# Key projection in whole thirds of 500 columns in every second chunk

### Which function is being tuned?

```python
k = context @ Wk.T            # (16, 1500, 128), plus a bias in layer 0
v = context @ Wv.T
scores = einsum('bhqd,bhkd->bhqk', q, k)     # scaled
attn = softmax(scores + mask, axis=-1)
out = einsum('bhqk,bhkd->bhqd', attn, v)
x = x + tanh(gate) * out
x = x + tanh(gate2) * experts(x)
```

### What was edited?

A new function `k_third` does the projection of 500 columns in one matmul. It is called in chunks 6, 8 and 10, and chunks 7, 9 and 11 have no projection. Its waits are those of the first half before, and ScalarE's copies stay in chunks 7, 9 and 11.

```diff
+            def k_third(pe, b, th, dst, free):
+
+                if th == 0:
+                    pe.wait_ge(s[f"ctx_in{b % NX}"], ctx_count(b))
+                pe.wait_ge(*free)
+                nc.tensor.matmul(dst[:, 0:TK], w_k[L][:, :], ctx_sb[:, b % NX, TK * th:TK * th + TK],
+                                 start=True, stop=True).then_inc(s["k_made"], 1)
+
...
-                if c >= 6 and b + 3 < B:
+                if c in (6, 8, 10) and b + 3 < B:
                     th = (c - 6) // 2
-                    k_proj(pe, b + 3, th, c % 2, aux, (s["v_copied"], v_count(b + 2)) if b and th == 0
+                    k_third(pe, b + 3, th, aux, (s["v_copied"], v_count(b + 2)) if b and th == 0
                            else (s["k_f_ready"], k_count(b + 3, th)))
```

### What did one profiled run look like?

How to read it: one execution, slowest core, us unless ns; L and a number is a source line. 1 busy time by engine, 2 the same in 40 slices (tenths; PEclk the granted TensorE clock), 3 DMA queues, 4 the chain that set the end, 5 groups by cost and what they waited for, 6 DMA issues and landing times. The chain is left out here.

```text
span 1096.7 us, 36329 instructions
## 1 busy us (share of the span) xinstructions
PE 958.5 (87%) x15724; PEld 608.7 (56%) x15724; DVE 644.1 (59%) x893; ACT 598.0 (55%) x862; POOL 376.1 (34%) x513
## 2 busy tenths in 40 slices
PE   4269999999999986799955899999999998729997
PEld 3135666666666655555532466666666665624553
DVE  5756666666666665344436666666666666263443
ACT  5255666666666664454421566666666666404443
POOL 5545545554455400330000554455445540010000
PEclk8577999999999998899985999999999999958999
DMA  9885766666656522642604366456645640012221
GB/s 221 193 239 141 196 169 182 173 184 185 185 162 198 151 62 78 159 110 81 147 9 125 104 159 154 128 126 165 149 134 131 161 124 17 4 38 71 82 72 43
DMA packets 116883, 142.94 MB, mean 130 GB/s; under 512 B 20129, under 2 KB 104906, under 8 KB 116275
## 3 DMA queue, kind: packets, MB, share of 16 engines
q1 hardware_dynamic: 114754, 139.83, 48.0%
q10 hardware_dynamic: 1344, 0.58, 0.3%
q0 software_dynamic: 624, 0.17, 0.2%
HBM read 62.93 MB, written 0.67 MB: 58 GB/s over the span
## 5 line engine op out<-in xcount | busy, mean ns | idle before, releaser
L612 DVE TENSOR_REDUCE mx<-ring 120x2 f32<-120x1000 f32 x372 | 446.3, 1200 | 240.2 <-PE ring L384 240.2
L592 ACT ACTIVATE e_sb<-wide 128x896 f32<-128x896 f32 (+1 forms) x384 | 352.2, 918 | 236.1 <-PE wide L418 204.9
L441 PE MATMUL bank<-e_sb,v_sb 128*32 128x168 f32 (+1 forms) x3072 | 191.5, 321 | 3.3 <-ACT e_sb L592 2.3
L384 PE MATMUL ring<-shared,q_all 64*56 64x500 bf16 x1488 | 153.9, 403 | 30.7 <-DVE mx L612 20.1
L418 PEld LDWEIGHTS wide<-q_all,shared 64*128 64x128 bf16 x6144 | 109.4, 95 | 88.5 <-issue 78.3
L418 PE MATMUL wide<-q_all,shared 64*128 64x56 bf16 x6144 | 152.0, 187 | 4.6 <-DMA q_all<-shift_sb 4.2
L1201 DVE TENSOR_TENSOR u_all<-ffb,e_sb 128x448 f32<-128x448 f32 x128 | 81.9, 646 | 122.6 <-PE wide L1161 102.2
L342 PE MATMUL bank<-ctx_sb,w_k 128*128 128x250 f32 x352 | 124.5, 438 | 9.1 <-DMA ctx_sb<-in_ctx_t 6.8
L856 POOL TENSOR_TENSOR k_f<-k_f,k_hi 128x500 f32<-128x500 f32 x90 | 105.3, 1170 | 61.1 <-ACT k_f L550 54.8
L353 PE MATMUL bank<-w_v,ctx_sb 128*128 128x128 f32 (+1 forms) x696 | 124.6, 303 | 0.0
L1161 PE MATMUL wide<-u_all 128*128 128x448 f32 x256 | 118.4, 550 | 4.7 <-DVE u_all L1201 4.7
(11 more groups left out here) (182 smaller groups left out, 777.8 us busy)
## 6 DMA issues: line engine op xcount, KB each, us to landing
shared<-k_hi SPq DMA_DIRECT2D x288, 125.0 KB, 3.1
shared<-k_mid SPq DMA_DIRECT2D x192, 125.0 KB, 3.2
ctx_sb<-in_ctx_t SPq DMA_DIRECT2D x31, 750.0 KB, 5.4
shared<-k_lo SPq DMA_DIRECT2D x96, 125.0 KB, 3.4
mask_sb<-in_mask SPq DMA_DIRECT2D x102, 109.4 KB
e_sb<-gate_scratch SPq DMA_DIRECT2D x16, 448.0 KB, 3.7
shared<-in_mask SPq DMA_DIRECT2D x4, 1312.5 KB, 23.5
ffb<-in_fw SPq DMA_DIRECT2D x16, 256.0 KB, 2.5
```

The costliest lines, as they stand in the source:

```text
L384: m = nc.tensor.matmul(dst[64 * pp:64 * pp + S, h, 0:TK], q_all[side, 2 * i + pp, q0:q0 + S], k_stack[side, b % NK, 2 * i + pp, cols], sta ...
L441: nc.tensor.matmul(acc[32 * j:32 * j + 32, 0:3 * S], v_sb[0:keys(c), b % 2, c, j, 0:32], e_sb[0:keys(c), c % 3, 4 * S * j:4 * S * j + 3 * ...
L592: nc.scalar.activation(e_sb[0:keys(c), c % 3, :].rearrange("k (p h q) -> k p h q", h=2, q=S), wide[c % 2][0:keys(c), :, 0:4 * TR].rearrang ...
L612: nc.vector.tensor_reduce(out=mx[0:64 + S, b % 2, n // 4, n % 4, :], in_=ring_at(k)[0:64 + S, :, 0:TK], axis=AX, op=ALU.max).then_inc(s["r ...
```

### What were the times without the change?

| | us |
|---|---|
| median of 3 runs (lowest, highest) | 1101.99 (1097.48, 1102.79) |
| profiled execution, its own time | 1098.52 |
| its span in the trace | 1096.7 |
| TensorE matmul busy | 958.5 (87%) |
| VectorE busy | 644.1 (59%) |
| ScalarE busy | 598.0 (55%) |
| GpSimd busy | 376.1 (34%) |

### What did the forecast say?

TensorE's order bounds chunks with a projection, the ring between VectorE and TensorE those without. Growth 1.26, less 0.37 returned, plus 0.2 wait, is 1.1 us a batch; 26 batches add 28 us, predicted 1129 us, range 1117 to 1140.

### What happened to the run time?

New time over old: 1.0192, so slower.

| | before | after |
|---|---|---|
| median, us (lowest, highest; runs) | 1102.39 (1097.48, 1103.04; 4) | 1121.97 (1119.44, 1124.96; 4) |
| ratio, 95% interval | | 1.0192 [1.0161, 1.0223] |
| profiled execution, its own time, us | 1098.52 | 1124.96 |
| its span, us | 1096.7 | 1123.2 |

The kernel became slower by 19.6 us. The changed kernel's profiled execution is the slowest of its four, and the other kernel's, at 1098.52 us, lies 3.9 us under its median, so the two traces are further apart (26.5 us) than the medians.

What follows compares the result with a forecast made beforehand.

Steps and rivals of the forecast that it cites:

- Each even chunk was to grow by 0.42 us: Chunks 6, 8 and 10: a whole third instead of a half adds 0.42 us each, 1.26 us in all, none hidden.
- The third was put at 1.04 us: TensorE's projection of 500 columns: 0.19 us fixed start plus 0.85 us for four passes, against 0.62 us for a half.
- The odd chunks were to give back 0.37 us in all: Without projection, chunk 7 gains nothing, chunk 9 goes from 1.94 to 1.71 us, chunk 11 from 1.94 to 1.80.
- The third of chunk 10 was to wait about 0.2 us: With chunk 9 shorter by 0.23 us, the matmul needing the bank ScalarE copies from waits about 0.2 us.
- 1.1 us a batch in 26 batches were to make 28 us: Sum 1.26 - 0.37 + 0.2 = 1.1 us a batch, over thirteen batches of each layer projecting keys ahead.
- The forecast of 1129 us: Whole kernel: predicted time 1129 us, range 1117 to 1140; chance of slower by over 0.5% was 0.94.
- The rival: TensorE alone paces, odd chunks return all their time, only 78 spared 0.19 us starts count: 1087 us; faster by >0.5%: 0.03.
- the three spared starts of 0.19 us: Fixed start of a projection on TensorE, 0.19 us each; the rival counted 78 spared in the kernel.

Runs made afterwards that it cites:

- the second (25.2 us): The changed kernel measured again, unedited, beside the unedited kernel before on one chip: 1125.72 us against 1100.50, ratio 1.0228.

### Why was the prediction right in sign and mechanism, and 2 to 7 us too high?

**What decided the time.** Each batch is worked off in 12 chunks of 128 keys, and in the last six, chunks 6 to 11, TensorE also projects the keys of a later batch: before, 250 columns in each chunk; now 500, a whole third, in the even ones and none in the odd ones. These six chunks went from 11.02 to 12.13 us a batch, because TensorE's work was made uneven while the other half of the loop stayed as it was. There is one PSUM tile, `ring`, for the scores whose maxima VectorE takes (a reduction of 1.20 us), and TensorE's fill and VectorE's reduction take turns. That loop alone needs 1.71 us in an ordinary chunk, TensorE's own work 1.79 with 250 columns of projection in it. With 500 columns TensorE needs 2.20 us, 0.42 above where it was, and with none about 1.2, but the loop doesn't let a chunk fall under 1.71. This was shown by shortening the reduction to 0.68 us, by leaving out half of its columns: then the chunks without a projection fell to 1.18 to 1.31 us, the chunks with halves stayed as they were, and whole thirds beat halves, 10.38 against 11.01 us a batch.

**Each even chunk was to grow by 0.42 us.** Right: 1.78 to 2.20 us. The third was put at 1.04 us on TensorE, 0.85 of them for its columns and the rest a fixed start, and it held TensorE for 1.04. Two halves back to back held it as long, so where the work stands counts and not the form of the matmul. The 0.85 us are what 500 columns, in two projections one behind the other, took in the trace of the kernel before, at a granted clock of 1.00. The Trainium skill, FP8 and Floating Point Precision, section TensorE Precision Notes, has true float32 take four passes through the array. With that, 500 columns would take 500 x 4 / 2.4 = 833 ns at the upper clock of 2.4 GHz, an estimate, and the trace agrees.

**The odd chunks were to give back 0.37 us in all.** Right: chunk 7 nothing, chunk 9 0.23 us, chunk 11 0.14 us. The batches without key projections had shown these floors before anything was changed.

**The third of chunk 10 was to wait about 0.2 us until ScalarE had copied the one before out of its PSUM bank.** Right: 0.22 us. With ScalarE's copies moved one chunk ahead, chunk 10 fell from 2.42 to 2.20 us, and the kernel took 1118.3 us, 18.0 us over the kernel before, measured beside it.

**1.1 us a batch in 26 batches were to make 28 us.** The chunks held: 1.11 us in each regular batch, in both traces of each kernel. The forecast of 1129 us (its own sum gives 1130), 27 over the kernel before, was too high by 7 us for the first measurement (19.6 us) and by 2 for the second (25.2 us); the traced pairs differ by 26.5 and 26.6 us. The step that was mis-sized is the conversion of chunks into kernel time. It took everything outside these chunks as equal. The kernel before lost 3.0 and 1.9 us in its two traces to irregular waits, 2.2 and 0.9 of them in chunk 0 for the DMA that brings the softmax shift, the rest of unknown cause; the changed one lost none in the same batches. A likely reason for the waits in chunk 0 is that the changed kernel has 5.93 instead of 5.65 us between the scores of chunk 9 and the next batch's, in which that shift must arrive. It fits that chunk 0 was never longer than 1.82 us in four traces of kernels with a whole third, as one matmul or as two halves, in the even chunks, but no run moved this time alone, so it is argued and not shown. Stray waits in other chunks came there too (3.6 us with two halves). What remains between 26.5 us and the 19.6 us of the medians is within what single executions of one kernel differ by (1119.4 to 1130.9 us for the changed one). What makes up that spread stays open; the granted clock in the first batch of a layer is one part that the traces show.

**The rival: if TensorE alone set the pace, the kernel would take 1087 us.** It was false here. Once the reduction was shortened its mechanism held in the chunks: 0.63 us a batch less with thirds, which is the three spared starts of 0.19 us and little more.

The Trainium skill, Perfetto Trace Analysis, section Optimizing Tensor Performance, says that larger matmuls are more efficient when possible. By TensorE's busy time this case agrees (958.5 to 947.4 us). By the kernel's time it doesn't, and the measurement decides: the kernel became slower by 19.6 us.

### What carries over to other kernels?

When two engines take turns on one buffer and their periods are close (here 1.79 and 1.71 us), even work in each step is worth more than fewer, larger instructions: the step that gets more pays in full, and the one that gets less is held by the other engine. Look for stretches of the same kernel where the work in question is absent; they show the floor before anything is built. And when a step is shortened, check what else has to be ready at its end: here ScalarE's copy had ended 0.06 us ahead of the matmul that needs its bank, and that became a wait of 0.22 us.

### What did the runs show of the hardware?

A float32 matmul of 250 columns with 128 by 128 weights, behind the bfloat16 scores with their tiles of 64 rows, holds TensorE for 0.62 us, where its columns take 0.425. The other 0.19 us are as long as one weight load (0.19 us); whether they are that load was not tested. A second matmul directly behind the first doesn't pay them again: two of 250 columns take 1.04 us together, one of 500 the same.

In the first batches of a layer's attention the granted clock differs between executions that do the same work. In layer 1 one stretch took 34.0 us at 0.55 with two halves in the even chunks, and 29.5 us at 0.84 with whole thirds; in layer 0 of the same two traces it was 31.9 us at 0.79 and 35.1 us at 0.57.
